# Asking for the next layer's first four edge inputs and node tiles in the tail of the old layer (a five-layer graph network)

### What is the reference?

```python
def reference(x, src, dst, edge_attr_32, ...):
    h = relu(layernorm(x))
    x = x + first_gnn(h, edge_index, W1, b1, W2, b2)       # segment sum over 25000 edges, then an MLP
    h = relu(layernorm(x))
    x = x + _L1_gnn_ref(h, edge_index, edge_attr_32, ...)
    return x

def _L1_gnn_ref(x, edge_index, edge_attr, W1, b1, W2, b2, We1, be1, We2, be2, res_w, dot_scale, ln_g, ln_b):
    N, D, E, ED, L = (100000, 64, 12500, 32, 5)
    for l in range(L):
        h = leaky(x @ W1[l] + b1[l]) @ W2[l] + b2[l]
        e = leaky(edge_attr @ We1[l] + be1[l]) @ We2[l] + be2[l]
        msg = h[src] * e * dot_scale[l]
        agg = segment_sum(msg, dst, num_segments=n)
        out = x + agg * res_w[l]
        x = layernorm(out) * ln_g[l] + ln_b[l]
    return x
```

### What was edited?

A layer's tail asks for the edge inputs and node tiles of the next layer's bodies 0 and 1 right after the last state store, and for those of bodies 2 and 3 after the last node store but one; in layers 1 to 4 the loads at the old place are left out for bodies 0 to 3. Node tile 24 shares buffer 0 with node tile 0 of the next layer and is still read then, so it gets a fifth buffer. After layer 3, which no node bodies follow, the four node tiles are loaded too (tiles 0 to 3 again) and never read.

```diff
--- before.py
+++ after.py
@@ -1414,7 +1414,7 @@
         t1 = {k: sb(f"t1_{k}", [P, S2]) for k in ("tw", "df", "m2", "d2", "var", "ln", "rs", "nb")}
         t0["st"], t1["st"] = sb("t0_st", [P, S2, 6]), sb("t1_st", [P, S2, 6])
 
-        XN = sb("XN", [CP, 4, NB, F])
+        XN = sb("XN", [CP, 5, NB, F])
         CT = sb("CT", [CP, NB, F])
         tn = {k: sb(f"tn_{k}", [CP, NB]) for k in ("tw", "df", "m2", "d2")}
         tn["st"] = sb("tn_st", [CP, NB, 6])
@@ -1481,6 +1481,10 @@
 
             return isinstance(b.i, int) and b.i == BODIES - 1
 
+        def xn_slot(b):
+
+            return 4 if final_body(b) else b.w
+
         def once(b):
             return b.value("once", b.layer + 1)
 
@@ -1502,7 +1506,26 @@
                 sp.sem_inc(k, 16)
             sp.wait_ge(cleared, 1)
 
+            def asked(b):
+
+                return isinstance(b.i, int) and b.i < 4 and not (isinstance(b.layer, int) and b.layer == 0)
+
+            def load_next(ws):
+                def step(b):
+                    sp.wait_ge(s["msg"], b.now)
+                    sp.wait_ge(xn_in[b.w], b.in4())
+                    edges = [b.value(("edges", w), (b.layer + 1) * BODIES + w) for w in ws]
+                    nodes = [b.value(("nodes", w), ((b.layer + 1) % (L - 1) * BODIES + w) * CHAIN) for w in ws]
+                    row = [b.at(4 - w) for w in ws]
+                    for k, w in enumerate(ws):
+                        wait_apart(sp, sp_passed, (sn["row"], row[k]))
+                        sp.dma_start(XN[:, w], x1_d[bass.ds(nodes[k], CHAIN), :].rearrange("(p g) f -> p g f", g=NB)).then_inc(xn_in[w], 16)
+                        sp.dma_start(E2[:, w, :], e_d[bass.ds(edges[k], 1)].rearrange("o p c -> (o p) c")).then_inc(ea_in[w], 16)
+                return step
+
             def load_ea(b):
+                if asked(b):
+                    return
                 sp.wait_ge(s["msg"], b.oldest)
                 sp.dma_start(E2[:, b.w, :], e_d[bass.ds(b.layer * BODIES + b.i, 1)].rearrange("o p c -> (o p) c")).then_inc(ea_in[b.w], 16)
 
@@ -1528,8 +1551,10 @@
                 sp.dma_start(ST[:, b.w].rearrange("p g f -> p (g f)"), st_d[before_rows(b), :]).then_inc(st_in[b.w], 16)
 
             def load_nodes(b):
+                if asked(b):
+                    return
                 sp.wait_ge(sn["row"], b.oldest)
-                sp.dma_start(XN[:, b.w], x1_d[node_rows(b), :].rearrange("(p g) f -> p g f", g=NB)).then_inc(xn_in[b.w], 16)
+                sp.dma_start(XN[:, xn_slot(b)], x1_d[node_rows(b), :].rearrange("(p g) f -> p g f", g=NB)).then_inc(xn_in[b.w], 16)
 
             def load_targets(b):
                 sp.wait_ge(sl["gone"], b.at(2, L - 1))
@@ -1556,12 +1581,13 @@
 
                     for w in range(4):
                         sp.wait_ge(xd_out[w], 16 * ((BODIES + 3 - w) // 4) + 16)
+                        sp.wait_ge(xn_in[w], (L - 1) * (16 * ((BODIES + 3 - w) // 4)) + 16)
 
             all_layers(sp, begin,
                        [(4, load_ea), (4, load_nodes), (1, load_ahead), (0, store_first), (0, store_nodes)],
                        [(4, load_ea), (4, load_nodes), (4, load_state), (1, load_ahead), (0, store_state), (0, store_nodes)],
                        [(4, load_ea), (4, load_state), (1, load_targets)],
-                       tails=[[(1, load_ahead), (0, store), (1, store), (0, store_nodes), (1, store_nodes)] for store in (store_first, store_state)])
+                       tails=[[(1, load_ahead), (0, store), (1, store), (1, load_next((0, 1))), (0, store_nodes), (1, load_next((2, 3))), (1, store_nodes)] for store in (store_first, store_state)])
 
         @block.gpsimd
         def _(pool):
@@ -1964,7 +1990,7 @@
             def n_stats(b):
                 dve.wait_ge(xn_in[b.w], b.in4())
                 for g in range(NB):
-                    last = nc.vector.bn_stats(tn["st"][:, g, :], XN[:, b.w, g, :])
+                    last = nc.vector.bn_stats(tn["st"][:, g, :], XN[:, xn_slot(b), g, :])
                 last.then_inc(sn["stats"], 1)
 
             def n_moments(b):
@@ -1972,7 +1998,7 @@
 
             def n_centre(b):
                 dve.wait_ge(sn["in"], b.prev)
-                nc.vector.scalar_tensor_tensor(CT[:], over(tn["tw"][:], F), -0.5, XN[:, b.w], ALU.mult, ALU.add).then_inc(sn["centred"], 1)
+                nc.vector.scalar_tensor_tensor(CT[:], over(tn["tw"][:], F), -0.5, XN[:, xn_slot(b)], ALU.mult, ALU.add).then_inc(sn["centred"], 1)
 
             def n_cf(b):
                 dve.wait_ge(sn["cross"], b.now)
@@ -2014,7 +2040,7 @@
 
             def n_add(b):
                 dve.wait_ge(sn["out"], b.now)
-                nc.vector.tensor_tensor(ON[0:CP, b.u], ON[0:CP, b.u], XN[:, b.w], ALU.add).then_inc(sn["row"], 1)
+                nc.vector.tensor_tensor(ON[0:CP, b.u], ON[0:CP, b.u], XN[:, xn_slot(b)], ALU.add).then_inc(sn["row"], 1)
 
             def begin(l):
```

### Where does the old version spend its time?

The page is one execution under the profiler, slowest core; times in us unless marked ns, Lnnn a source line. Parts: engine busy times, 40 slices in busy tenths (PEclk is TensorE's granted clock), DMA queues, the critical chain, the costliest instruction groups (busy, mean ns, idle before and its releaser), DMA issues.

```text
span 3662.4 us, 56175 instructions
## 1 busy us (share of the span) xinstructions
PE 2464.5 (67%) x11786; PEld 1315.8 (36%) x11786; DVE 2473.5 (68%) x9881; ACT 2001.7 (55%) x5224; POOL 2046.9 (56%) x1992
## 2 busy tenths in 40 slices
PE   3777877848997466666577775777667786444333
PEld 2444444423443233333344443444334443111111
DVE  3666666647776477888599985989769996322322
ACT  0222223215665488888478884788758876222222
POOL 3777777750000777776355534555355553677776
PEclk9988888879998688889799997999879997555555
DMA  7654555527775233333233332333323333111210
GB/s 280 202 123 117 142 122 120 139 55 244 254 253 183 60 120 117 116 119 122 94 123 112 115 120 67 122 120 106 112 77 120 121 108 104 65 58 59 70 50 23
DMA packets 283888, 442.61 MB, mean 121 GB/s; under 512 B 111769, under 2 KB 122365, under 8 KB 281600
## 3 DMA queue, kind: packets, MB, share of 16 engines
q1 hardware_dynamic: 189636, 370.86, 30.4%
q0 software_dynamic: 80000, 36.56, 6.6%
q10 hardware_dynamic: 14096, 33.75, 2.4%
HBM read 267.98 MB, written 198.94 MB: 127 GB/s over the span
## 4 chain that ended last, share of the span: by engine, by line
DVE 22%; PE 16%; ACT 15%; issue 9%; POOL 3%; DMA 2%; DVEq 0%; ACTq 0%; POOLq 0%; SPq 0%
DVE ly_WT L1985 6%; ACT ly_NS L1805 4%; ACT ly_NS L1797 3%; DVE ly_t_st L1939 3%; PE banks L1647 3%; PE banks L1722 2%; DVE ly_tn_st L1967 2%; ACT ly_ST L1784 2%; PE banks L1720 2%; PE bank L1677 2%; POOL ly_ST L1592 2%; DVE ly_WT L2003 2%; PE banks L1654 1%; DMA ly_ST<-st_d,ly_gi 1%; PE banks L1628 1%
## 5 line engine op out<-in xcount | busy, mean ns | idle before, releaser
L1592 POOL DMA_INDIRECT ly_ST<-st_d,ly_gi x800 | 861.0, 1076 | 705.2 <-issue 307.3
L1577 POOL DMA_INDIRECT ly_X<-x_d,ly_gi x400 | 412.9, 1032 | 122.3 <-issue 122.3
L862 POOL DMA_INDIRECT agg_d<-fs_sums,fs_addi x200 | 329.7, 1649 | 158.3 <-issue 89.2
L1985 DVE TENSOR_REDUCE ly_WT<-ly_SQ 125x10 f32<-125x640 f32 x400 | 325.0, 813 | 80.3 <-ACT ly_SQ L1826 80.2
L1647 PE MATMUL banks<-ly_XT,wcur 64*128 64x512 f32 x500 | 178.1, 796 | 227.2 <-ACT ly_XDT L1762 227.0
L1700 PE MATMUL banks<-rhs,ly_TT 64*125 64x320 f32 x1600 | 324.2, 508 | 0.0
L1939 DVE BATCH_NORM_STATS2 ly_t_st<-bank 128x6 f32<-128x64 f32 x1000 | 143.5, 217 | 218.0 <-PE bank L1677 217.4
L1826 ACT ACTIVATE ly_SQ<-banks 125x640 f32<-125x640 f32 x400 | 276.4, 692 | 22.3 <-PE banks L1700 18.9
L1628 PE MATMUL banks<-ident,ly_ST 128*128 128x128 f32 x500 | 102.8, 343 | 240.7 <-DMA ly_ST<-st_d,ly_gi 236.6
L874 POOL DMA_INDIRECT fs_G<-in_x_dram,natd x200 | 211.8, 1059 | 80.9 <-issue 57.0
L1797 ACT ACTIVATE ly_NS<-bank,ly_t_nb,ly_t_rs 128x64 f32<-128x64 f32 x800 | 248.1, 443 | 0.0
(11 more groups left out here) (347 smaller groups left out, 6503.2 us busy)
## 6 DMA issues: line engine op xcount, KB each, us to landing
ly_ST<-st_d SPq DMA_DIRECT2D x100, 512.0 KB, 5.6
st_d<-ly_NS SPq DMA_DIRECT2D x75, 512.0 KB, 6.1
e_d<-fs_E SPq DMA_DIRECT2D x125, 256.0 KB
ly_E<-e_d SPq DMA_DIRECT2D x125, 256.0 KB, 7.8
st_d<-ly_NS SPq DMA_DIRECT2D x25, 1024.0 KB, 7.2
agg_d<-flags ACTq DMA_DIRECT2D x16, 1566.5 KB, 32.3
ly_XN<-x_d SPq DMA_DIRECT2D x100, 250.0 KB
out_dram<-ly_ON SPq DMA_DIRECT2D x100, 250.0 KB
```

The lines of the kernel that those rows point to most:

```text
L862: pool.indirect_dma_start(out=agg_d, out_offset=bass.IndirectOffsetOnAxis(ap=addi[:, i % 2, h:h + 1], axis=0), in_=sums[:, i % 2, h, :], i ...
L1577: pool.indirect_dma_start(out=X1[:, b.w, k, :], out_offset=None, in_=x1_d, in_offset=bass.IndirectOffsetOnAxis(ap=gi[:, b.w, k:k + 1], axi ...
L1592: pool.indirect_dma_start(out=ST[:, b.w, k, :], out_offset=None, in_=st_rows, in_offset=bass.IndirectOffsetOnAxis(ap=gi[:, b.w, k:k + 1], ...
L1985: nc.vector.tensor_reduce(WT[:, b.u, 2 * q:2 * q + 2, :, 0], SQ[:, q % 2].rearrange("p a (l f) -> p a l f", f=F), AX.X, ALU.add).then_inc( ...
```

### How long did it take before?

| | before |
|---|---|
| median of 3 runs (lowest to highest) | 3665.11 us (3663.23 to 3669.7) |
| the profiled execution: its time, its span | 3664.03 us, 3662.4 us |
| busy, share of the span: PE / DVE / ACT / POOL | 67% / 68% / 55% / 56% |
| granted TensorE clock, mean | 0.825 |
| the layers (from about 1200 us on), starts of layers 1 to 4 by the copy to wcur | 1787.6, 2225.5, 2665.9, 3106.8 us |

### Faster or slower?

Faster: a run takes 0.71% less time than it did.

| | before | after |
|---|---|---|
| median of 4 runs (lowest to highest) | 3667.0 us (3663.23 to 3669.7) | 3639.18 us (3638.21 to 3646.41) |
| ratio, 95% interval | | 0.9929 (0.9912 to 0.9946) |
| the profiled execution: its time, its span | 3664.03 us, 3662.4 us | 3638.47 us, 3636.8 us |
| granted TensorE clock, mean | 0.825 | 0.827 |
| idle time of VectorE before n_stats, ended by a node tile | 23.1 us, 3 times | none |

Faster by 0.7%. In the changed kernel the instructions of the same place answer to the earlier trace rows: the view of line L1993 (n_stats) names its count, durations and then what ended its engine's idle time. Nothing stands under that heading any more.

A forecast was written before the change was run, and what follows sets the result against it. At layer crossings every engine waits for VectorE, and VectorE for the first node tile. Removing three such waits gave 3665.1 - 23.1 = 3642.0 us; with small corrections 3642.5 us was predicted, 3638 to 3650 in 8 of 10 cases.

The forecast's parts named there:

- its starting point of 3665.1: Whole kernel before the change: the time from which the prediction subtracted 23.1 us, giving 3642.0 us.
- an earlier start of later bodies: Bodies after the crossings: starting them earlier may give a little; no size was named.
- The new waits that it allowed for: Crossings: early loads contending with the lookups, and a new short wait, may take 1 to 2 us each time.
- The wait lies on the path that sets the end: Layer crossings: TensorE's first work hangs on the centred tile, so VectorE's wait counts, 23.1 us over three crossings.
- A request behind the last state store comes early enough: Old layer's tail: tile issued about 19 us earlier; a flight of some 7 us ends before VectorE is free.
- The lookups have slack: Crossing shown: body 1's lookups, issued by 2232.71, keep 7 us for landing before TensorE turns them at 2239.8.
- Nothing is gained into the last layer: Crossing into the last layer: no node work, first message waits for TensorE; no gain, four unread tiles (1 MB) moved.
- The edge inputs and the other tiles only change their order: Crossings: node stores and edge inputs were said only to change their order; no size was given.
- The sum, 23.1 us less 1 to 2 us each time for new waits: Whole kernel: 3665.1 - 23.1 = 3642.0 us; contention with lookups and a new short wait may take 1 to 2 us each time.

The follow-up runs named there:

- the second timing: The changed kernel with no further edit, timed again against the kernel before, on another occasion than the result: 3639.09 us, ratio 0.9942.

### Why was the prediction right?

The prediction put 3642.5 us, in a range of 3638 to 3650, and 3639.18 us was measured; what it named as the cause is the cause. The crossings between layers alone, 21.8 us off its starting point of 3665.1, would have given 3643.3 us. That the time came out some 4 us lower comes from elsewhere, of which the prediction said only that an earlier start of later bodies may give a little; there it was lucky. The new waits that it allowed for did not come, and one small wait hid behind the first and needed the other early requests.

The main cause of the measured gain: when a layer of this kernel ended, VectorE copied the new weights and then waited 7.45, 7.90 and 7.74 us, at the three crossings that lead to node work, for the first node tile (125 partitions x 2 KB), which SyncE asked for only after the old layer's last node store. Asked for early, the tile is there, and all 23.1 us of waiting are gone, and the three crossings are 21.8 us shorter in sum. With this one 250 KB tile asked for early and the seven other transfers left at the old place the kernel took 3642.72 us, against 3662.64 us for the kernel before on the same chip; with the seven moved and this one left it took 3658.49 us, and 20.0 us of the wait were back.

Two things held the request back in the kernel before, and the change removes both: the old layer's last node store stood ahead of it in SyncE's program, and the old layer's last node tile, in the same buffer, was read until the last node row was done. At the second crossing that row ended at 2225.08, its store was issued by 2225.39, and the tile was asked for at 2226.64:

```profile
2212.93 12.46 SPq L1552 DMA_DIRECT2D out_dram<-ly_ON  x2
2224.39 0.69 DVE L2017 TENSOR_TENSOR ly_ON<-ly_ON,ly_XN 125x512 f32<-125x512 f32 x1
```

Moving the request without the spare buffer could therefore have gained some 1.6 us a crossing at most, an estimate from 2226.64 less 2225.08. No run tried it; the two changes were only made together.

- *The wait lies on the path that sets the end.* Held. TensorE had no work of the new layer before the centred tile. Between the copy of the weights and the new layer's first scan the three crossings took 67.1 us before and 44.4 us after, 22.7 us less for 23.1 us of wait taken away. Measured from the old layer's last scan (the step of VectorE that every edge body has once) they gave 21.8 us.
- *A request behind the last state store comes early enough.* Held. At the second crossing it went out at 2203.26 and was read at 2221.26, 18.0 us later, against a flight of about 7 us.
- *The lookups have slack.* Held. GpSimd's lookups for the second edge body were issued 7.3 us before TensorE turned them at the second crossing, and 5.2 us before at the first; TensorE shows no wait on them there. The early loads did hold up the last state store, on which the lookups wait, though by less than this slack: the first lookup started 3.6 us after the store's issue before the change and 3.8 to 3.9 us after it since, and at the first crossing, where the store is 1024 KB and not 512, 5.0 us before and 6.1 us since.
- *Nothing is gained into the last layer.* Held. That crossing took 43.1 us before and after (42.6 us in a second trace of the changed kernel). VectorE there waits 11.4 us for TensorE, which works through an MLP at a granted clock of 0.50, and not for an edge input, before and after alike. The four tiles that are loaded and never read cost nothing that shows.
- *The edge inputs and the other tiles only change their order.* Nearly. With tile 0 alone moved, tile 1 came 0.93 to 1.02 us late at each crossing, since its need moved forward by 7.9 us, counted from the copy of the weights, and its request by 0.5 us. The crossings were 0.6 us longer in sum than with the whole change.
- *The sum, 23.1 us less 1 to 2 us each time for new waits.* No new wait came. What the crossings gave is still 1.3 us less than the wait, in sum and not each time. The measured ratio, 0.9929 with an interval of 0.9912 to 0.9946, is a gain of 20 to 32 us, and the second timing's 0.9942 (0.9926 to 0.9959) one of 15 to 27 us; 21.8 us from the crossings lies in both. The 26 to 28 us between the first medians are more than the crossings gave. Outside the crossings the two traces of the changed kernel are 3.8 and 5.3 us shorter than the one of the kernel before, spread over the layers differently each time. Stretches within a layer differ by up to 3.1 us between two executions of the same kernel; whether the rest is such chance or an effect of the change stays open.

TensorE's clock explains none of the crossings' gain. In the wait of the kernel before (columns: us, busy time and instructions of PE, PEld, DVE, ACT, POOL, then granted clock, mean busy share of the 16 DMA engines, GB/s) TensorE did nothing and was granted half speed (0.50, 1.2 GHz):

```profile
2226.00:2234.00 8.00, 0.00 (x0) 0.00 (x0) 0.10 (x2) 0.00 (x0) 6.31 (x8) 0.50 0.66 185
```

It was at 0.50 already in the 16 us ahead of this wait, with TensorE busy for 7.2 of them. The changed kernel has 0.50 from 2204 to 2222 as well, with TensorE busy for 8.5 of these 18 us. In both kernels the clock comes back to full (1.00, 2.4 GHz) a few us after TensorE's first work of the layer. These stretches, before the change first and then after it, start 1.4 and 2.1 us after that first work (2236.57 and 2223.94):

```profile
2238.00:2240.00 2.00, 2.00 (x8) 0.80 (x7) 0.00 (x0) 1.14 (x2) 1.39 (x3) 0.50 0.34 126
2240.00:2242.00 2.00, 1.87 (x10) 1.01 (x11) 1.26 (x6) 1.99 (x3) 1.65 (x2) 0.94 0.25 81
```

```profile
2226.00:2228.00 2.00, 2.00 (x8) 1.02 (x8) 0.00 (x0) 1.41 (x2) 1.69 (x2) 0.50 0.04 8
2228.00:2230.00 2.00, 1.91 (x10) 0.83 (x10) 1.89 (x10) 1.56 (x3) 1.52 (x4) 0.91 0.02 2
```

The clock reads 0.50 in the first stretch and over 0.90 in the second in both, so the half-clock stretch at the start of a layer is only moved forward with the early tile, not seen to be shortened by it.

### What carries over to other kernels?

Where a pipeline restarts, look for the load that the first engine waits for, and ask what stands ahead of its issue: here it was an unrelated store ahead of it in SyncE's program, and behind that a buffer shared with the old layer's last tile, free only when that store's row was done. The data were not what it waited for. One spare buffer and one early request took 21 of the 22 us that the crossings gave. The other seven requests took away a wait of 1 us a crossing, of which 0.6 us in all is seen there. Before the saving is booked, subtract from the next arrival (here the lookups, 5 to 7 us of slack) the time by which its need moves forward, and do the same for everything that is left at the old place.

### What did the runs show of the hardware?

A node tile of 125 partitions x 2 KB takes 6.8, 7.0 and 5.9 us from issue to use at the three crossings with hardly anything beside it (all other early loads moved, this one left), and 6.7, 7.3 and 7.1 us with seven loads beside it (the kernel before). During the lone flight of 7.0 us the mean busy share of the 16 DMA engines is 0.28 to 0.43 in its four middle microseconds, at 85 to 117 GB/s. Contention with the other loads therefore does not make the tile's time. In the kernel before, at the crossing shown, the share is 0.74 to 0.93 from 2228 to 2233, while the eight loads fly. It stands near a third again, at 121 to 131 GB/s, when the first tile has landed (columns as above):

```profile
2234.00:2235.00 1.00, 0.00 (x0) 0.00 (x0) 1.00 (x8) 0.00 (x0) 0.69 (x2) 0.50 0.38 131
2235.00:2236.00 1.00, 0.00 (x0) 0.00 (x0) 0.90 (x7) 0.00 (x0) 0.69 (x2) 0.50 0.33 121
```

An edge input is of nearly the same size, 256 KB in 128 partitions x 2 KB. In the last layer of the kernel before, where no node tile is in flight, it is much quicker from issue to landing (the view of its load, line L1507, from 3120 to 3560 us):

```profile
DMA to landing us min/median/max: 2.5/2.7/2.9
```

The Trainium skill's page "DMA: Bandwidth & Descriptors" (section "Why a DMA increments its semaphore by 16 and not by 1") states that a transfer runs on the largest number of engines up to 16 that divides the slowest dimension on both sides. By that rule 125 partitions get 5 of the 16 engines, an estimated share of 0.31 for a tile alone, and 128 partitions get all 16. The trace's 0.28 to 0.43, with the lookups and the node store in it, lies near that estimate, and the edge input's shorter flight is what the rule would have too. No run here changed the shape of the tile, so that its 6 to 7 us come from the shape is argued and not shown.
